# Token lists of the first expert block: products of one-hot matrices in place of a table scattered to memory, and shared layers that begin inside the attention

**Profile.** The page is one execution under the profiler, slowest core; times in us unless marked ns, Lnnn a source line. Parts: engine busy times, 40 slices in busy tenths (PEclk is TensorE's granted clock), DMA queues, the critical chain, the costliest instruction groups (busy, mean ns, idle before and its releaser), DMA issues. The chain is left out here.

```text
span 943.4 us, 16347 instructions
## 1 busy us (share of the span) xinstructions
PE 772.5 (82%) x4410; PEld 614.8 (65%) x4411; DVE 491.5 (52%) x1644; ACT 277.9 (29%) x756; POOL 420.8 (45%) x462
## 2 busy tenths in 40 slices
PE   4899997689990699999994789899596069999995
PEld 2788886455660467777763567677484069999994
DVE  2688885543330655555543798988382113333331
ACT  1355553012220144444441243333241012212220
POOL 1334442044765354545543775766363034443431
PEclk8799998799995699999998598978695569999998
DMA  7333333313100144444463223434458355555550
GB/s 205 133 129 107 127 108 128 76 18 21 20 1 0 44 137 137 141 135 140 135 128 97 78 62 113 137 111 110 63 72 80 84 191 193 176 186 201 183 165 1
DMA packets 62011, 103.12 MB, mean 109 GB/s; under 512 B 22313, under 2 KB 43273, under 8 KB 60556
## 3 DMA queue, kind: packets, MB, share of 16 engines
q1 hardware_dynamic: 48076, 73.08, 28.1%
q0 software_dynamic: 13600, 27.33, 11.5%
q10 hardware_dynamic: 288, 2.10, 0.6%
HBM read 82.77 MB, written 22.44 MB: 112 GB/s over the span
## 5 line engine op out<-in xcount | busy, mean ns | idle before, releaser
L599 POOL DMA_INDIRECT U<-normed,idx x95 | 92.0, 968 | 98.6 <-DVE idx L1119 79.5
L584 POOL TENSOR_TENSOR U<-U,mx 128x1232 f32<-128x1232 f32 x32 | 72.1, 2252 | 97.9 <-DVE mx L1208 97.6
L1046 PE MATMUL bank<-R,U 128*128 x380 | 104.9, 399 | 5.3 <-issue 3.5
L1091 PE MATMUL bank<-X,R 128*128 128x128 f32 x736 | 88.5, 280 | 0.0
L1091 PEld LDWEIGHTS bank<-X,R 128*128 128x128 f32 x736 | 86.8, 197 | 0.1
L1104 PE MATMUL bank<-R,X 128*128 x368 | 83.1, 379 | 0.0
L1046 PEld LDWEIGHTS bank<-R,U 128*128 128x128 f32 x380 | 66.1, 194 | 19.0 <-issue 11.1
L1104 PEld LDWEIGHTS bank<-R,X 128*128 128x128 f32 x368 | 68.2, 190 | 8.4
L577 POOL DMA_INDIRECT U<-expert_out,slot_cur x64 | 63.3, 989 | 22.9 <-issue 15.8
L517 POOL DMA_INDIRECT table<-tok_cur,slot_cur x64 | 61.5, 962 | 26.5 <-issue 13.4
L1494 DVE SCALAR_TENSOR_TENSOR U<-U,bank 128x128 f32<-128x128 f32 x95 | 27.3, 288 | 80.7 <-ACT U L745 80.7
(11 more groups left out here) (185 smaller groups left out, 1539.0 us busy)
## 6 DMA issues: line engine op xcount, KB each, us to landing
R<-in_w SPq DMA_DIRECT2D x31, 1024.0 KB, 8.4
R<-in_gu SPq DMA_DIRECT2D x8, 1024.0 KB, 5.5
expert_out<-U SPq DMA_DIRECT2D x48, 128.0 KB
expert_out<-xr SPq DMA_DIRECT2D x47, 128.0 KB, 2.3
normed<-xr SPq DMA_DIRECT2D x32, 128.0 KB, 1.7
R<-in_down SPq DMA_DIRECT2D x8, 512.0 KB, 3.8
x<-X SPq DMA_DIRECT2D x16, 128.0 KB, 2.9
X<-in_x ACTq DMA_DIRECT2D x1, 1536.0 KB, 7.8
```

The costliest lines, as they stand in the source:

```text
L584: pool.tensor_tensor(s3, s3, mx[u][:, :].unsqueeze(2).to_broadcast([P, H, S2]), ALU.subtract).then_inc(T["sub"], 1)
L599: pool.indirect_dma_start(xg0[u], None, xn_d[0], bass.IndirectOffsetOnAxis(idx[u][:, :], 0)).then_inc(EX[0]["gath"][u], 16)
L1046: mm = pe.matmul(bank[2 + u][:, 0:2 * F0], xgT0[u][:, c, :], gu_w[:, c, bass.ds(e, 1), :].rearrange("p a n -> p (a n)"), start=(c == 0), s ...
L1091: mm = pe.matmul(bank[1 + 2 * v + f // 4][:, (f % 4) * P:(f % 4 + 1) * P], w1_of[v][:, c, f * P:(f + 1) * P], xgT1[v][:, c, :], start=(c = ...
```

**Old kernel.**

- median of three runs: 941.39 us
- the profiled execution's own time: 945.26 us
- its span: 943.4 us
- busy PE / PEld: 772.5 / 614.8 us
- busy DVE / ACT / POOL: 491.5 / 277.9 / 420.8 us
- mean granted clock of TensorE: 0.875

**Reference program.**

```python
# B*T = 2048 tokens, D = 256, E = 32 experts of width 128, shared width 512
x = x + xattn0(layernorm(x), ctx, bias)
flat = layernorm(x)
logits = flat @ router_w.T + router_bias
scores = softmax(logits); topk_scores, topk_idx = top_k(scores, 4)
topk_scores = topk_scores / topk_scores.sum(-1)
h = silu(flat @ gate_w[e].T) * (flat @ up_w[e].T)        # for the chosen e
expert_out = h @ down_w[e].T
out = sum over the 4 chosen of topk_score * expert_out
out = out + silu(flat @ sgate_w.T) * (flat @ sup_w.T) @ sdown_w.T
x = x + out
x = x + xattn1(layernorm(x), ctx, mask)                   # with biases
x = x + ffn1(layernorm(x))                                # top 1 of 8 experts
```

**Patch.** The table in memory, its 64 writes and its read go away for the first block. `slot` is now the choice's place among the experts' tiles, 128 * tile + row. For each tile of tokens and each choice, GpSimd builds a one-hot matrix of the row (128 tokens x 128 rows) and VectorE one of the tile, multiplied by the token's number in two parts (128 tokens x 2 x 96); TensorE adds the 64 products up in one bank, and the sum of the two parts is the list of tokens of every expert tile. The steps that lead there are spread over the shared layers' steps. The shared layers' first two steps are put in the attention's last steps, the two barriers around the shared layers go, `kv(1)` moves to the shared layers' step 11 (VectorE's part to step 10), the gathers of the experts' rows take their indices straight from `idx_all` with six buffers instead of four, and the experts' loop of TensorE and the shared layers' loops are written out.

```diff
+            def rows_of_tiles(t):
+                if t == 0:
+                    pe.wait_ge(R0["plan_e"], 1)
+                pe.wait_ge(R0["oh_row"], t + 1)
+                pe.wait_ge(R0["oh_tile"], t + 1)
+                for j in range(TOPK):
+                    mm = pe.matmul(bank[7][:, 0:2 * PLAN0], oh_row[t % 4][:, j, :],
+                                   oh_tile[t % 4][:, j].rearrange("p a i -> p (a i)"),
+                                   start=(t == 0 and j == 0), stop=(t == NT - 1 and j == TOPK - 1))
+                mm.then_inc(R0["placed_mm"], 1)
...
@@ TensorE, shared(t) @@
+                if t == 1:
+                    counts0()
+                if t == 3:
+                    ranks()
+                if t == 4:
+                    plan_experts0()
+                if 6 <= t < 10:
+                    for a in range(4):
+                        rows_of_tiles(4 * (t - 6) + a)
+                if t == 11:
+                    pe.wait_ge(R0["idx_all"], 1)
+                    kv(1)
...
@@ TensorE @@
-            attention(0)
-            pe.wait_ge(AT["copied"], 2 * NT)
-            kv(1)
-            phase_barrier(pe, 1)
...
-            shared_steps(pe, shared)
-            phase_barrier(pe, 2)
+            attention(0)                # calls shared(-2) and shared(-1) in its last steps
+            for t in range(NT - 1):
+                shared(t)
...
+            experts0(-3)
+            shared(NT - 1)
+            for s in range(-2, TILES0):
+                if s == 0:
+                    pe.wait_ge(SH["x"], NT)
+                    pe.wait_ge(KV["k_sb"], 2 * KC)
+                experts0(s)
+            phase_barrier(pe, 1)
...
@@ GpSimd @@
-            phase_barrier(pool, 1)
-            routing(pool, 0)             # 64 table writes, then the read
...
+            pool.wait_ge(R0["split"], 2)
+            for t in range(NT):
+                need(pool, R0["placed_mm"], t - 3)
+                for j in range(TOPK):
+                    a = t * TOPK + j
+                    ins = pool.tensor_scalar(oh_row[t % 4][:, j, :], iota[:, :], row_f[:, a:a + 1], None, ALU.is_equal)
+                ins.then_inc(R0["oh_row"], 1)
+
+            for u in range(2):
+                pool.wait_ge(RT["saved"][u], 16 * NT // 2)
+            pool.wait_ge(R0["idx_all"], 1)
+            for i in range(TILES0):
+                need(pool, EX[0]["xt_mm"], i - NXG + 1)
+                pool.indirect_dma_start(xg0[i % NXG], None, xn_d[0], bass.IndirectOffsetOnAxis(idx_all[:, i:i + 1], 0)
+                                        ).then_inc(EX[0]["gath"][i % NXG], 16)
...
@@ VectorE @@
+            def tiles_of(t):
+                dve.wait_ge(R0["split"], 1)
+                need(dve, R0["placed_mm"], t - 3)
+                for j in range(TOPK):
+                    a = t * TOPK + j
+                    ins = dve.scalar_tensor_tensor(
+                        out=oh_tile[t % 4][:, j], in0=iota[:, 0:PLAN0].unsqueeze(1).to_broadcast([P, 2, PLAN0]),
+                        scalar=tile_f[:, a:a + 1], in1=tok_parts[:, t, :].unsqueeze(2).to_broadcast([P, 2, PLAN0]),
+                        op0=ALU.is_equal, op1=ALU.mult)
+                ins.then_inc(R0["oh_tile"], 1)
+
+            def rows0():
+                dve.wait_ge(R0["placed_mm"], NT)
+                dve.tensor_copy(idx_tens[:, :], bank[7][:, PLAN0:2 * PLAN0]).then_inc(R0["chain"], 1)
+                dve.wait_ge(R0["chain"], 11)
+                dve.tensor_tensor(idx_all[:, :], bank[7][:, 0:PLAN0], idx_tens[:, :], ALU.add).then_inc(
+                    R0["idx_all"], 1)
...
             def shared_step(t):
                 shared_hidden(t)
                 shared(t)
-            shared_steps(dve, shared_step)
+                if t == 0:
+                    choices()            # one-hots of the experts, summed over the choices
+                if t == 2:
+                    plan0()              # tiles of each expert
+                if t == 3:
+                    weights()
+                if t == 3:
+                    places0()            # place of each choice, from the ranks
+                if t == 5:
+                    slots0()             # slot, split into tile and row
+                if 5 <= t < 9:
+                    for a in range(4):
+                        tiles_of(4 * (t - 5) + a)
+                if t == 9:
+                    rows0()
+                if t == 10:
+                    kv(1)
+            attention(0)                 # calls shared_step(-1) before its last but one step
+            shared_steps(shared_step, 0, NT - 1)
```

More of the change, by code:

```diff
@@ L178, in build @@
         o = max(o, temp_at + 4 * FS + 2 * NT)
-        for i in range(4):
+        for i in range(NXG):
             v, o = cut(U, o, (D,))
             xg0.append(v)
-        assert o <= PICKED_END - NT * TOPK * E0
+        assert o <= TEMP_END
         o = 0
@@ L228, in build @@
         at_r2 = E0 * D + KC * 2 * FS + FS // P * D
-        oh = cut(R2, at_r2, (NT * TOPK, E0))[0]
-        ohr = cut(R2, at_r2 + NT * TOPK * E0, (NT * TOPK, E0))[0]
+        oh, o = cut(R2, at_r2, (NT * TOPK, E0), BF16)
+        ohr, o = cut(R2, o, (NT * TOPK, E0))
+        pair, _ = cut(R2, o - NT * TOPK * E0, (2, NT, E0))
+        place_of, o = cut(R2, o, (NT, E0))
+        oh_row, oh_tile = [], []
+        at = o - NT * E0 - NT * TOPK * E0
+        for i in range(4):
+            if i == 3:
+                at = o
+            v, at = cut(R2, at, (TOPK, P), BF16)
+            oh_row.append(v)
+            v, at = cut(R2, at, (TOPK, 2, PLAN0), BF16)
+            oh_tile.append(v)
+        o = at
+        tile_i, o = cut(R2, o, (NT * TOPK,), I32)
+        row_i, o = cut(R2, o, (NT * TOPK,), I32)
+        tile_f, o = cut(R2, o, (NT * TOPK,))
+        row_f, o = cut(R2, o, (NT * TOPK,))
+        assert o <= E1 * FC1 * D
         last16 = UW - 2 * E1
@@ L266, in build @@
         bank = [ctx.enter_context(nc.psum_tensor(f"bank{i}", [P, 512], F32)) for i in range(8)]
+        rows_T = [(bank[6], bank[5])[t] if t < 2 else bank[4] for t in range(NT)]
+        kv_v = [[bank[2 + b][0:S2, 0:D] for b in range(B)], [bank[7][0:S2, b * D:(b + 1) * D] for b in range(B)]]
+        kv_k = [[bank[m][:, 0:B * S2] for m in range(KC)], [bank[7][:, m * B * S2:(m + 1) * B * S2] for m in range(KC)]]
         phase_end = sem("phase_end")
@@ L343, in attention_steps, with shared_steps @@
             steps(eng, step, -5, 4, 10, NT + 2, 2)
-        def shared_steps(eng, step):
-            steps(eng, step, -2, 4, NT - 4, NT - 1, 4)
+        def shared_steps(step, first, last):
+            for t in range(first, last + 1):
+                place[0] = t % 4
+                step(t)
         def experts0_steps(eng, step):
@@ L360, in load_expert @@
             return expert(eng, regs, v, ne)
[L362 to L369, removed]
         def expert(eng, regs, v, ne):
@@ L447, in _, with shared_rows @@
                 sp.dma_start(down_w[:, e, :], A["down"][:, e, :]).then_inc(experts0_in, 16)
+            def shared_rows(t):
+                sp.dma_start(rows_in[t % 4], xn_d[0][t * P:(t + 1) * P, :]).then_inc(SH["rows"][t % 4], 16)
+            for u in range(2):
+                sp.wait_ge(RT["saved"][u], 16 * (NT // 2 - 1))
+            sp.wait_ge(AT["xt_mm"], NT)
+            shared_rows(0)
+            shared_rows(1)
+            save_rows(sp, 0, NT - 2, 0)
+            sp.dma_start(gu_w[:, :, E0 - EP:, :], A["gu"][:, :, E0 - EP:, :]).then_inc(experts0_in, 16)
+            save_rows(sp, 0, NT - 1, 1)
+            sp.dma_start(down_w[:, E0 - EP:, :], A["down"][:, E0 - EP:, :]).then_inc(experts0_in, 16)
+            sp.wait_ge(RT["xt_mm"], NT)
+            for u in range(2):
+                sp.wait_ge(RT["saved"][u], 16 * NT // 2)
+            shared_rows(2)
+            shared_rows(3)
+            for t in range(4, NT):
+                sp.wait_ge(SH["xt_mm"], t - 3)
+                shared_rows(t)
             kv_values(sp, 1)
             sp.dma_start(bo_row[0:1, :], A["bo"]).then_inc(bo_in, 16)
[L450 to L463, removed]
             def store(i):
@@ L500, in _, with routing1 @@
             steps(sp, first_weights, 0, 4, PLAN1 - 4, TILES1 - 1, 4)
[L501 to L530, removed]
+            phase_barrier(sp, 4)
+        def routing1(pool):
+            pool.wait_ge(RTL[1]["scattered"], 16 * NT)
+            pool.wait_ge(RT["planned"], 15)
+            pool.indirect_dma_start(places[0:PLAN1, :], None, table_d.rearrange("(r p) a -> r (p a)", p=P),
+                                    bass.IndirectOffsetOnAxis(plan_row[0:PLAN1, :], 0)).then_inc(RT["table"], 16)
         @block.gpsimd
         def _(pool):
-            pool.memset(zeros, 0).then_inc(zeros_set, 1)
             pool.memset(ones16[:, :], 1.0)
@@ L592, in _ @@
             attention(0)
-            phase_barrier(pool, 1)
-            routing(pool, 0)
[L596 to L606, removed]
+            pool.wait_ge(R0["split"], 2)
```

(105 more changed lines are left out.)

274 lines of the change are left out of this document (131 added, 143 removed).

**Predicted.** Bound in turn by a serial opening of the shared layers, TensorE, then a wait for GpSimd; 941.4 us less 40 for the experts' earlier start and 3 for clock, index copies and barriers gives 898 us, range 886 to 911.

**After the run.** Change in run time: -3.9%.

The kernel takes 908.42 us (median of ten runs, 899.75 to 914.84) where the kernel before takes 942.5 us beside it (936.25 to 950.17). The ratio is 0.9614, with a 95% interval of 0.9573 to 0.9655: 34 us faster by the medians, 32 to 40 us by the interval. The prediction said 898 us, range 886 to 911.

The account below looks back on a forecast made before the run.

Parts of the forecast that it names:

- The opening: Before the first shared sum: two shared steps inside the attention's end bring it from 199.36 to near 177 us, about 22 us earlier.
- The gap before the experts: Between the last shared sums and the experts' first transpose: experts start 2 to 3 us after the sum instead of 36.4.
- The experts' start: First transpose of the first block's experts: near 278 us instead of 318.34 us, 40 us earlier.
- The work put between the shared sums: Inside the 14 shared steps: products 6 us, keys and values 3 us, VectorE waits 6 to 8 us; last sum near 275.
- The two prices of work: Inside the shared steps on TensorE: 64 list products of 192 columns, 6 us; second block's key and value products, 3 us.
- The waits: Inside the shared steps: TensorE waits 6 to 8 us for VectorE, which does one-hots, counts and places between the sums.
- GpSimd's comparisons: 64 comparisons during the shared layers, the softest term: perhaps 0.45 us each with overhead, 29 us in four steps, just hidden.
- The fear that they might be the bound at 2.25 us each: GpSimd's comparisons total 144 us, lists come some 70 us after the shared layers, kernel about 965 us; chance of slower 0.03.
- The experts' stretch: In the first block's experts: the clock does not fall before them, index copies and barriers go, 3 us more gained.

**Why the prediction was right, by two errors that cancelled in part.**

**The main cause.** The kernel is 34 us faster because TensorE no longer stands in two gaps around the first block's shared layers. The shared layers pass one tile of 128 tokens per step, and each step ends with a sum written by VectorE; a step with nothing added lasts 5.82 us. The larger gap was mainly the wait for 64 serial table writes on GpSimd: between the fifteenth of these sums and the experts' first transpose stood 36.4 us before and none after. With half of the writes taken out of the kernel before and nothing else changed, that gap shrank by 29.0 us to 7.4 us and the kernel got 23 us faster (ratio to the kernel before 0.9758). The smaller gap was the opening: the first shared sum came at 199.4 us and comes at 173.4 us. Of both together, 63 us, the change gives 50 us back in the shared layers, and it earns 19 us more in the experts, 14 of them by writing TensorE's loop out.

**The opening, forecast 22 us earlier, measured 26.0 us.** Right in kind, a little short in size. With the shared layers' first steps put behind the attention again, and all else of the change kept, the first sum moved 9.5 us later, to 182.9 us. So the overlap brings the smaller part, 7.6 to 9.5 us. The rest, 16.5 us or a little more, is put down to what no longer stands before the first sum: the second block's keys and values, the barrier with the wait for rows (6.13 us), and the experts' one-hots and ranks. No run parts these.

**The gap before the experts, forecast to go but for 2 to 3 us, measured gone.** Right. The token lists stand at 273.8 us and the first gathers at 276 us, 30 us before TensorE reaches the first tile at 305.5 us. The experts' start was forecast 40 us earlier, though, and came 12.8 us earlier, and the fault is in the next term.

**The work put between the shared sums, forecast 15 to 17 us, measured 49.8 us.** This is the step that failed. The prediction added 6 us for the list's 64 products, 3 us for the keys and values, and 6 to 8 us of waits for VectorE. The two prices of work were right: products that run on end took 1.15 us for twelve, 6.1 us for 64, and the step with the keys and values took 3.9 us over a plain one, 0.8 us of it a wait. The waits were mis-sized. In the fourteen steps TensorE waited 12.3 us for VectorE, 8.2 us of it at the products, and 11.0 us for GpSimd, for which the prediction had put nothing. And nothing was put for the clock. By an estimate, what waits and work at full clock leave over is some 14 us: 12.4 us in the four steps with products (39.4 us over plain steps, less 19.2 us of waits and 7.8 us for 16 groups at 0.49 us) and 1.8 us in the step that waits for the experts' one-hots. The granted clock was 0.69 and 0.75 in the stretches with products, and the four shared matmuls behind the wait took 3.62 us instead of 1.88 us.

The four steps with products took 22.0, 13.8, 13.6 and 13.4 us. As the instructions stand, VectorE starts a step's 16 one-hots when it has written the step's sum, and TensorE wants them in that very step, ahead of the shared work, so most of VectorE's 5.7 us is in series. In the first of the four steps it is GpSimd: no one-hot was made ahead, and its first 16 comparisons take 10.4 us. Two runs show that it is the order. With the products moved to the next step and no work taken away, TensorE waited for VectorE's one-hots no longer, the granted clock over the 30 us behind the first of these steps was 0.94 instead of 0.77, the experts started 17.2 us earlier, and the kernel gained 2.3% of the kernel before in all (ratio 0.9383 against 0.9614). With all of GpSimd's comparisons put on VectorE, ahead of its own, GpSimd's 41 us were gone and the kernel was no faster (ratio 0.9631): the first of the four steps fell from 22.0 to 19.3 us, and the four together grew from 62.7 to 67.0 us.

**GpSimd's comparisons, forecast about 0.45 us each and just hidden, measured 0.65 us.** The fear that they might be the bound at 2.25 us each was not borne out, but they are not hidden either: four tiles of them take 10.4 us, more than a plain step. As the kernel stands they bound only the first step with products. With the products a step later GpSimd worked for 42.8 us on end, and the products waited for it alone. The Trainium skill, in "GPSIMD Engine Reference", section "4.1 Engine selection", calls operations with one input on GpSimd roughly line-rate beside VectorE. For 128 columns this case does not show that: 0.65 us there, and 0.87 us for four, 0.22 us each, on VectorE. A share that does not depend on the width would do it, and no run here varied the width.

**The experts' stretch, forecast 3 us shorter, measured 18.6 us shorter.** This error stands against the other. The prediction named the clock and the index copies, and took the written-out loop for nothing. With the loop put back and four buffers in place of six, the stretch took 184.5 us, with four buffers alone 170.9 us, and as changed 170.0 us: the loop costs 13.6 us, the buffers 0.9 us. The remaining 4.1 us go to a start at full clock (the granted clock was 0.68 in the experts' first 12 us before and is 1.00 after) and to the gathers without index copies; no run parts these two. The kernel before, then the changed one (busy us of TensorE's matmuls and weight loads, VectorE, ScalarE and GpSimd, then the granted clock, the busy share of the DMA engines and GB/s):

```profile
318.00:330.00 12.00, 11.19 (x39) 8.10 (x40) 5.67 (x36) 3.90 (x13) 4.64 (x6) 0.68 0.23 68
```

```profile
305.50:318.00 12.50, 11.44 (x59) 8.75 (x58) 7.38 (x44) 4.94 (x17) 5.68 (x6) 1.00 0.23 66
```

**The time.** 898 us forecast, 908.4 us measured. The cost of the shared steps was set 34 us too low; against it stand gains set too low, 4 us in the opening, 3 us at the experts' start and 16 us in the experts. The range held the time by luck as much as by working: two terms of the sum were each off by more than the sum was, and in opposite directions.

**What to carry to other kernels.**

When work of three engines is threaded into a pipelined stage that one engine bounds, a sum of busy times can be its price only if each producer runs a whole step ahead of its consumer and needs no longer for its share than a step lasts. Look in which step each engine stands for the same piece. When both are in the same one, take the wait at full length, and the matmuls behind it at the lower clock. Serial transfers on GpSimd, 0.96 us each here, are worth replacing even by work that keeps GpSimd busy for 41 instead of 61.5 us and adds 23 us on VectorE, if that work can end inside a stage that runs anyway. And count a loop's rounds on the engine that bounds a stage: here a round of four tiles cost 0.65 us more than the same four tiles written out.

**What was not expected of the hardware.**

- TensorE at full clock, shown as busy for 116 of 120 us in a loop, was busy for 120 of 120 us with the loop written out and ran 9% more matmuls (625 against 575): a busy share of 97% hid most of what the loop cost.
- A GpSimd comparison of 128 columns took 0.65 us and the same on VectorE 0.22 us; VectorE's 128x192 one-hots took 0.35 us each while GpSimd was idle (four in 1.40 us) and 0.33 to 0.39 us while it compared (16 in 5.35 to 6.25 us), so neither slowed the other much.
- The first row gather after the table's read took GpSimd 3.06 us, in the kernel before and with half of the writes, and the later ones 0.95 us; without a table read ahead of it the first took 1.10 us. No run here shows why.
